# First-layer products and second-layer transposes placed anew in a fused two-layer spectral graph network

## The edit

In the front: `BESIDE` goes from 58 to 56, and the work of the graphs beside the reflections starts four reflections later, where the wait for the weights now stands. Three of the four W1 products go before the row products of a reflection, the fourth behind them. Every fourth sweep of the rounds gets no graphs, and the six pivots' sweeps get three each; a graph's stages now span 13 ticks, so two graphs overlap by one tick, and some Sturm steps are moved by one to three ticks.

In the tail: a second-layer item now transposes h (four transposes), multiplies by `W1`, copies the result out (`hw1`), and then makes one product with `U`; ScalarE's copy of the transposed h comes between the second and the third exponential instead of after the fourth. The product of Z's `x2` with `UTI` moves ahead of Y's key, and `W2` of X behind the transposes of Z's softmax. VectorE takes phi before gp in every step, the second half of the softmax's scaling after phi where X is a first-layer item, and `probT` before `x2`.

```diff
@@ -171,6 +171,7 @@
         SLOTS = 8
         hw, hwo = sb("hw", N, SLOTS, HID), sb("hwo", N, 4, HID)
+        hw1 = sb("hw1", N, 2, HID)
         negm, ssq, vare, rstd = (sb(n, N, 4) for n in ("negm", "ssq", "vare", "rstd"))
         xs = sb("xs", N, SLOTS, DIN)
@@ -234,16 +235,23 @@
                 yield divmod(t, QS), (None, None, None)
-        BESIDE = N // 2 - 2
+        LATE = 4
+        BESIDE = (N - 2 - LATE) // 2 - 1
         AHEAD = 16 * (GRAPHS // SLOTS)
+        def beside_sweeps(k):
+
+            before = min(k, ROUNDS * SWEEPS_ROUND)
+            if k < ROUNDS * SWEEPS_ROUND and k % SWEEPS_ROUND == SWEEPS_ROUND - 1:
+                return []
+            first = BESIDE + 3 * (k - before // SWEEPS_ROUND)
+            return [g for g in range(first, first + 3) if g < GRAPHS]
+
         def beside_sweep(k, g):
-            for place in range(3):
-                graph, i = BESIDE + 3 * k + place, g - (15 + 12 * place)
-                if graph < GRAPHS and 0 <= i < 12:
-                    return graph, i
-            return None, None
+            for place, graph in enumerate(beside_sweeps(k)):
+                if 0 <= g - (15 + 12 * place) < 13:
+                    yield graph, g - (15 + 12 * place)
         def bank(graph):
@@ -357,32 +365,37 @@
                 last.then_inc(S["phT"], 1)
-            def times_W1(g):
+            def times_W1(g, part):
                 pe.wait_ge(S["phTs"], g + 1)
-                for c in range(NC):
+                for c in part:
                     last = mm(b_f[0:N, bank(g):bank(g) + HID], aggT[:, g % 2, c * N:(c + 1) * N], w[0]["W1"][:, c, :],
                               start=(c == 0), stop=(c == NC - 1))
-                last.then_inc(S["phw"], 1)
-
-            pe.wait_ge(S["wloaded"], 16 * WLOADS)
+                if NC - 1 in part:
+                    last.then_inc(S["phw"], 1)
+
             for k in range(N - 2):
                 i = k % 2
...
                 pe.wait_ge(S["xcol"], k + 1)
                 mm(p_bc[0:N, 0:2], xh[:, i, 0:1].to_broadcast([N, N]), xh[:, i, :], start=True, stop=True).then_inc(S["norm2"], 1)
-                if k % 2 and k >= 3:
-                    turned_over(k // 2 - 1)
-                elif k % 2 == 0 and k >= 4:
-                    times_W1(k // 2 - 2)
+                j, half = (k - LATE) // 2, k % 2
+                if k == LATE:
+                    pe.wait_ge(S["wloaded"], 16 * WLOADS)
+                if half and j >= 1:
+                    turned_over(j - 1)
+                elif not half and j >= 2:
+                    times_W1(j - 2, range(0, 3))
                 pe.wait_ge(S["vcol"], k + 1)
...
                 mm(p_t[0:N, k:N], v, ident[0:N, k:N], start=True, stop=True).then_inc(S["rowV"], 1)
                 mm(p_o[0:N, 0:N], v, Qt, start=True, stop=True).then_inc(S["rowQ"], 1)
-
-            times_W1(BESIDE - 1)
+                if not half and j >= 2:
+                    times_W1(j - 2, range(3, NC))
+
+            times_W1(BESIDE - 1, range(NC))
             pe.wait_ge(S["diagin"], 1)
             mm(p_bc[0:N, 0:3 * N], ones[0:N, 0:N], diag6[:, 0:3 * N], start=True, stop=True).then_inc(S["diagrow"], 1)
@@ -426,11 +439,11 @@
                 if g == 8 and k:
                     spread(k - 1)
-                graph, stage = beside_sweep(k, g)
-                if stage == 4:
-                    turned_over(graph)
-                if stage == 7:
-                    times_W1(graph)
+                for graph, stage in beside_sweep(k, g):
+                    if stage == 3:
+                        turned_over(graph)
+                    elif stage == 7:
+                        times_W1(graph, range(NC))
                 if r is None:
                     continue
@@ -443,14 +456,14 @@
                 if seg + 1 < SEGS and i in (7, 27):
                     less_diagonal(r, seg + 1, i // 20)
-                if seg and i == 13 + late:
+                if seg and i == (16 if seg < SEGS else 13 + late):
                     pe.wait_ge(S["agreed"], n)
                     counts(seg - 1, range(HALF, LEAF)).then_inc(S["counted"], 1)
...
                     pe.wait_ge(S["agreed"], n)
                     neighbours(seg, 0, HALF)
-                if seg < SEGS and i == 32:
+                if seg < SEGS and i == 33:
                     if seg == 0:
                         pe.wait_ge(S["cntread"], r + 1)
@@ -515,8 +528,7 @@
                     reached(pe, "phi", base, X - 2)
                     for c in range(NC):
-                        last = mm(b_a[:, c * N:(c + 1) * N], h[:, X % 2, c * 128:(c + 1) * 128], U[:, :],
-                                  start=True, stop=True)
+                        last = transpose(b_a[:, c * N:(c + 1) * N], h[:, X % 2, c * 128:(c + 1) * 128], ident[0:N, 0:N])
                     last.then_inc(S["agg"], 1)
                 if on(base, Y):
@@ -529,9 +541,9 @@
                     reached(pe, "key", base, X - 2)
                     for c in range(NC):
-                        last = mm(b_h[0:HID, 0:N], w[1]["W1"][:, c, :], aggT[:, X % 2, c * N:(c + 1) * N],
+                        last = mm(b_h[0:N, 256:256 + HID], aggT[:, X % 2, c * N:(c + 1) * N], w[1]["W1"][:, c, :],
                                   start=(c == 0), stop=(c == NC - 1))
-                    last.then_inc(S["h1p"], 1)
+                    last.then_inc(S["hw1p"], 1)
                 if first:
@@ -545,10 +557,14 @@
                     mm(b_a[0:HID, :], w[layer(Y)]["pT"][:, :], x2[0:N + 1, Y % 4, :], start=True,
                        stop=True).then_inc(S["phip"], 1)
-                if on(base, X):
-
-                    reached(pe, "h1", base, X)
-                    mm(b_c[0:N, :], h1[:, X % 2, :], w[layer(X)]["W2"][:, :], start=True, stop=True).then_inc(S["x2p"], 1)
+                if last_layer:
+
+                    reached(pe, "hw1", base, second(X))
+                    mm(b_h[0:HID, 0:N], hw1[:, X % 2, :], U[:, :], start=True, stop=True).then_inc(S["h1p"], 1)
+                if on(base, Z):
+
+                    reached(pe, "x", base, Z - 1)
+                    mm(b_u[0:N, :], UTI[:, :], x2[0:N, Z % 4, :], start=True, stop=False)
                 if on(base, Y):
@@ -564,6 +580,10 @@
                                              prob[:, Z % 2, c, half * 128:(half + 1) * 128], ident[:, :])
                         last.then_inc(S["pt"], 1)
+                if on(base, X):
+
+                    reached(pe, "h1", base, X)
+                    mm(b_c[0:N, :], h1[:, X % 2, :], w[layer(X)]["W2"][:, :], start=True, stop=True).then_inc(S["x2p"], 1)
                 if on(base, Y):
@@ -572,11 +592,6 @@
                                   start=True, stop=True)
                     last.then_inc(S["valp"], 1)
-                if on(base, Z):
-
-                    reached(pe, "x", base, Z - 1)
-                    mm(b_u[0:N, :], UTI[:, :], x2[0:N, Z % 4, :], start=True, stop=False)
-                if on(base, Y):
                     reached(pe, "key", base, Y)
@@ -640,19 +655,20 @@
                 act.wait_ge(S["norm2"], k + 1)
                 A(scr[:, 0:1], p_bc[0:N, 0:1], ACT.Sqrt, bias=scr[:, 15:16]).then_inc(S["norm"], 1)
-                g = k // 2
-                if k % 2:
-                    if g < BESIDE:
-                        mean(g)
-                    if g >= 1:
-                        turned(g - 1)
-                    if g < BESIDE:
-                        squares(g)
+                j, half = (k - LATE) // 2, k % 2
+                if half:
+                    if 0 <= j < BESIDE:
+                        mean(j)
+                    if j >= 1:
+                        turned(j - 1)
+                    if 0 <= j < BESIDE:
+                        squares(j)
                 else:
-                    if g >= 1:
-                        centred(g - 1)
-                    if g >= 2:
-                        scaled(g - 2)
+                    if j >= 1:
+                        centred(j - 1)
+                    if j >= 3:
+                        scaled(j - 3)
+            scaled(BESIDE - 2)
             scaled(BESIDE - 1)
@@ -689,30 +705,30 @@
                 elif g == 14:
                     unit_root(k)
-                graph, stage = beside_sweep(k, g)
-                if stage == 0:
-                    mean(graph)
-                elif stage == 1:
-                    squares(graph)
-                elif stage == 2:
-                    centred(graph)
-                elif stage == 5:
-                    turned(graph)
-                elif stage == 9:
-                    scaled(graph)
+                for graph, stage in beside_sweep(k, g):
+                    if stage == 0:
+                        mean(graph)
+                    elif stage == 1:
+                        squares(graph)
+                    elif stage == 2:
+                        centred(graph)
+                    elif stage == 6:
+                        turned(graph)
```

(73 more changed lines are left out.)

## The program it belongs to

```python
_, U = jnp.linalg.eigh(Ln)                       # Ln: 120 x 120, from adj
def layer(h, ...):                               # h: (B, 120, 512)
    agg = jnp.einsum('vn,bvd->bnd', U, h)        # U^T h
    x = jax.nn.relu(agg @ W1 + b1) @ W2 + b2     # W1: 512 x 128, W2: 128 x 512
    g_x = maxpool2(conv(x, g_w, g_b))
    theta_x, phi_x = conv(x, th_w, th_b), maxpool2(conv(x, ph_w, ph_b))
    f = softmax(theta_x^T @ phi_x)               # 512 x 256 for each graph
    w_y = batchnorm(conv(f @ g_x, wo_w, wo_b))
    z = w_y + x
    return jnp.einsum('nv,bvd->bnd', U, z) + z
for L in (0, 1):
    x = x + layer(jnp.maximum(layernorm(x), 0.0), params[L])
```

## The kernel as it stood

| | |
|---|---|
| median of 3 runs | 3911.8 us (3906.65 to 3912.52) |
| profiled execution, time | 3902.69 us |
| profiled execution, span | 3900.9 us |
| TensorE busy | 3425.3 us (88%) |
| VectorE busy | 2491.8 us (64%) |
| ScalarE busy | 1535.1 us (39%) |
| GpSimd busy | 845.6 us (22%) |
| from 1265 us on: TensorE busy | 2567.11 of 2635 us |
| from 1046 to 1187 us (pivots' sweeps): TensorE and VectorE busy | 14.22 and 127.44 of 141 us |

### One profiled run, no edit

How to read it: one execution, slowest core, us unless ns; L and a number is a source line. 1 busy time by engine, 2 the same in 40 slices (tenths; PEclk the granted TensorE clock), 3 DMA queues, 4 the chain that set the end, 5 groups by cost and what they waited for, 6 DMA issues and landing times.

```text
span 3900.9 us, 54965 instructions
## 1 busy us (share of the span) xinstructions
PE 3425.3 (88%) x14702; PEld 2239.8 (57%) x14702; DVE 2491.8 (64%) x10221; ACT 1535.1 (39%) x4531; POOL 845.6 (22%) x2145
## 2 busy tenths in 40 slices
PE   5788868887703999999999999999999999999998
PEld 4677745555401666565666565665656665656665
DVE  6777788878897555555555555555555555555555
ACT  2444434444400434434444434444344444344433
POOL 0000024434330221112222122212121212121211
PEclk8555577778755999999999999999999999999999
DMA  3111111111100010111001111001110101100010
GB/s 84 39 39 42 39 33 42 40 41 43 38 1 1 21 27 20 31 33 29 27 20 29 29 35 27 20 27 32 29 32 20 27 26 33 34 20 27 22 30 16
DMA packets 93598, 117.34 MB, mean 30 GB/s; under 512 B 13887, under 2 KB 46723, under 8 KB 93299
## 3 DMA queue, kind: packets, MB, share of 16 engines
q1 hardware_dynamic: 93299, 113.89, 10.7%
HBM read 74.53 MB, written 39.32 MB: 29 GB/s over the span
## 4 chain that ended last, share of the span: by engine, by line
PE 54%; DVE 24%; ACT 12%; issue 7%; SPq 1%; DVEq 0%; POOL 0%; DMA 0%; ACTq 0%; POOLq 0%
PE ps_f L586 11%; ACT sb_prob L752 9%; DVE sb_nmax L1522 7%; PE ps_f L564 6%; PE ps_u L578 6%; PE ps_f L364 4%; PE ps_h L557 4%; PE ps_h L532 4%; PE ps_c L551 3%; PE ps_a L546 3%; PE ps_w L572 3%; DVE sb_phi L1505 2%; ACT sb_aggT L759 2%; PE ps_w L400 1%; PE ps_h L381 1%
## 5 line engine op out<-in xcount | busy, mean ns | idle before, releaser
L898 POOL TENSOR_TENSOR sb_prob<-sb_prob,sb_rinv 128x512 f32<-128x512 f32 x256 | 394.6, 1541 | 2121.7 <-DVE sb_rinv L1494 2121.7
L752 ACT ACTIVATE sb_prob<-ps_f,sb_nmax 128x256 f32<-128x256 f32 x1024 | 470.8, 472 | 799.3 <-DVE sb_nmax L1522 799.3
L1522 DVE TENSOR_REDUCE sb_nmax<-ps_f 128x4 f32<-128x1024 f32 x256 | 313.5, 1225 | 598.4 <-PE ps_f L586 598.4
L586 PE MATMUL ps_f<-sb_key,sb_x 121*128 121x256 f32 x2048 | 484.1, 379 | 0.0
L586 PEld LDWEIGHTS ps_f<-sb_key,sb_x 121*128 121x128 f32 x2048 | 387.0, 189 | 166.1 <-issue 97.1
L766 ACT ACTIVATE sb_key<-ps_h 121x256 f32<-121x256 f32 x256 | 98.1, 383 | 525.5 <-PE ps_h L557 525.5
L1517 DVE COPY sb_probT<-ps_f 128x512 f32<-128x512 f32 x256 | 177.1, 692 | 164.1 <-PE ps_f L564 164.1
L1529 DVE SCALAR_TENSOR_TENSOR sb_xs<-ps_u,sb_ushift,sb_xs 120x512 f32<-120x512 f32 x256 | 192.3, 751 | 138.3 <-PE ps_u L595 138.3
L551 PE MATMUL ps_c<-sb_W,sb_h 128*120 128x512 f32 x512 | 276.0, 620 | 2.1 <-ACT sb_h L762 2.1
L564 PE MATMUL ps_f<-sb_tab_ident,sb_prob 128*128 128x128 f32 x2048 | 265.7, 273 | 3.4 <-POOL sb_prob L898 3.4
L525 PE MATMUL ps_e<-sb_x,sb_gT 121*128 121x512 f32 x512 | 264.0, 597 | 0.8 <-DVE sb_x L1512 0.8
(11 more groups left out here) (476 smaller groups left out, 6405.8 us busy)
## 6 DMA issues: line engine op xcount, KB each, us to landing
sb_xs<-in_x_dram SPq DMA_DIRECT2D x256, 240.0 KB, 3.0
out_dram<-sb_xs SPq DMA_DIRECT2D x128, 240.0 KB, 2.5
hw_dram<-sb_hwo SPq DMA_DIRECT2D x128, 60.0 KB, 1.6
sb_hw<-hw_dram SPq DMA_DIRECT2D x128, 60.0 KB, 2.2
sb_W<-in_L_gnn_W_dram SPq DMA_DIRECT2D x4, 256.0 KB
sb_b<-in_L_gnn_b_dram SPq DMA_DIRECT2D x2, 240.0 KB
sb_tab_own<-tab_own_dram SPq DMA_DIRECT2D x1, 225.0 KB
sb_tab_notown<-tab_notown_dram SPq DMA_DIRECT2D x1, 225.0 KB
```

The costliest lines, as they stand in the source:

```text
L586: last = mm(b_f[:, c * NPOOL:(c + 1) * NPOOL], x2[0:N + 1, Y % 4, c * 128:(c + 1) * 128], key[:, Y % 2, :], start=True, stop=True)
L752: last = A(prob[:, Z % 2, c, :], b_f[:, c * NPOOL:(c + 1) * NPOOL], ACT.Exp, bias=nmax[:, Z % 2, c:c + 1], accum_out=rsum[:, Z % 2, c:c + 1])
L898: P.tensor_tensor(prob[:, Z % 2, :, 0:128], prob[:, Z % 2, :, 0:128], rinv[:, Z % 2, :].unsqueeze(2).to_broadcast([128, ROWCH, 128]), ALU. ...
L1522: reduce(nmax[:, Y % 2, :], b_f[:, :].rearrange("p (k m) -> p k m", m=NPOOL), AX.X, ALU.max, negate=True).then_inc(S["nmax"], 1)
```

## Forecast, written ahead of the run

The tail from about 1260 us was taken as bound by a nearly full TensorE, its work plus waits. Savings 64 + 25 + 9 + 12 + 22 - 5 = 127 us, taken as 122, gave 3790 us, range 3745 to 3835.

## Timing with the edit

Faster: a run takes 5.8% less time than it did.

The median fell from 3912.16 us (3906.65 to 3913.32, 4 runs) to 3684.61 us (3680.5 to 3687.3, 4 runs): a ratio of 0.942, 95% interval 0.9404 to 0.9436. The profiled executions have spans of 3900.9 and 3682.9 us, 218.0 us apart; the other 9.5 us come from the profiled execution of before, which at 3902.69 us was faster than its median.

A forecast was written before the change was run, and what follows sets the result against it.

The forecast's parts named there:

- the first-layer steps: Tail, 128 steps: x2·UTI put where the key's product waits for phi closes that gap; net 0.2 us each, 25 us.
- the second-layer steps: Tail, 128 steps: fewer TensorE passes, a shorter wait for aggT and filled gaps save 0.5 us each, 64 us.
- TensorE's wait for ScalarE's copy: Second-layer steps: the 0.27 us wait for aggT shrinks as the copy follows two exponentials, but some 0.15 us remains.
- the wider W1 product: Second-layer steps: wider W1 moving data gives back 0.06 us, beside about 0.22 for the new product with U.
- small gaps around the key's product: Second-layer steps: the U-product moved ahead of the key fills the wait for phi and pipeline gaps of about 0.3 us.
- strongest way to a slower kernel: Second-layer steps: longer chain exposed, 0.8 us times 128, 102 us lost against 63 won elsewhere, 3950 us; slower given 0.04.
- a collision that didn't come: First-layer steps: with the gap closed, transposes meet GpSimd's 1.54 us product about 0.25 us before it ends.
- Rounds: Front, six rounds: VectorE waits 41.9 us for counts behind first-layer products; with none there, 22 us are saved.
- The wait for the weights ahead of the first reflection: Front: TensorE waits 10.36 us for weights it does not use; its own column needs some, so 9 us saved.
- W1 in two parts in the reflections: Front: every second reflection waits 0.36 us for its row product behind W1; about 0.25 us times 56, 12 us saved.
- The graphs in the pivots' sweeps: End of the front, pivots' sweeps: eighteen products there cost 5 us.

## Looking back

### Why the prediction was wrong in size

The kernel became 227.5 us faster (3912.2 to 3684.6 us), where 122 were forecast. The direction was right, and each stage moved the way that was forecast; three terms were too small, by 50, 16 and 18 us, and one of them, the first-layer steps, had its cause wrong too.

**The main cause, and the main miss: the second-layer steps.** They fell from 11.13 to 10.24 us, 0.89 us each, 114 us in 128; the prediction put 0.5 us and 64. The whole tail alone, put back, costs 157.7 us of the 227.5. The step that failed is the price of TensorE's wait for ScalarE's copy (`aggT`) of the step's first product, which the product with `W1` reads. The prediction took it at the 0.27 us in brackets, and left 0.15 of it standing after the change, so 0.12 us of gain. Between the matmuls' starts of the kernel before one reads more:

```profile
2457.26 1.03 PE L525 MATMUL ps_e<-sb_x,sb_gT 121*128 121x512 f32 x2
...
2457.92 0.58 ACT L759 ACTIVATE sb_aggT<-ps_a 128x480 f32<-128x480 f32 x1
...
2458.56 1.15 PE L532 MATMUL ps_h<-sb_aggT,sb_W 128*128 128x120 f32 x8 [0.27 <-ACT sb_aggT L759]
```

The product L525 holds the next one up for 0.87 us when nothing has to be waited for (the same pair shows that after the change, and also with the old products and only the copy and the engines' orders new); here it is 1.30, so the wait was 0.43 us, and it went entirely: 55 us in 128 steps, the largest single part. The rest of the 0.89: the transposes save 0.47 us against the product with U (0.88 to 0.41 us, start to start) and the product with U behind W1 gives 0.21 back, so 0.26 net where the prediction had 0.15, since the wider W1 product cost nothing; and small gaps around the key's product went, some 0.18 us where the prediction had about 0.3. It said that the product of x2 with `UTI`, moved ahead of the key, fills them. With the old products put back and that move kept they are there again (0.95 and 0.53 us from UTI to the key and on to the transposes, against 0.86 and 0.44), so that move alone does not.

That the copy's place is the hinge is shown by putting it alone back behind the four exponentials: the step then takes 11.15 us, as before the change, and the kernel 3797.0 us. All that the shorter products save is then spent waiting. Put back alone, the old products cost less: the step takes 10.67 us and the kernel 3737.8. And the new, longer chain (transpose, copy, W1, copy, U, relu, W2) is hidden by TensorE's new order, in which UTI stands ahead of the key and W2 behind the softmax's transposes: with both at their old places the step takes 10.95 us and the kernel 3771.3, as W2 then waits 0.62 us for relu. So the exposure of that chain, which the prediction gave as its strongest way to a slower kernel, was real, and the new order answers it; which of the two moves does was not separated. The three losses, 0.91 us with the late copy, 0.43 with the old products and 0.71 with the old order, add up to 2.05 and not to 0.89: they are not shares of the gain.

**First-layer steps: the right gap, the wrong reason, and a collision that didn't come.** The prediction said that the key's wait for phi closes because the product of x2 with UTI stands ahead of the key, and that the transposes then meet GpSimd's scaling too early; net 0.2 us, 25 us. Measured: 9.42 to 9.10 us, 0.32 each, 41 us. With TensorE's old order the first-layer step still takes 9.09 us; with VectorE's old order, scaling ahead of phi, it takes 9.42 and the kernel 3730.1 us. So VectorE's order is the cause and the moved product is not: W2 or UTI serves there alike, if phi is first in VectorE's queue. The gap closed in the main, not wholly: the key starts 1.00 us after UTI, where it was 1.29 after W2 and 0.86 in second-layer steps. The collision didn't come, and by the rows that is because GpSimd's scaling, no longer beside VectorE's, fell from 1.54 to 1.04 us: at 1.54, which the prediction took as fixed, it would have ended 0.25 us after the transposes' weight load began (2427.18 + 1.54 against 2428.47). No run holds it at 1.54 in the new order.

**Rounds.** 22 us were forecast from emptying each round's last sweep; 40.1 came. With the graphs put back into the last sweeps (and out of the pivots' sweeps) the rounds are 23.5 us longer, between 22 and 29 by the spread of the traces: that term was about right. The prediction priced the moved Sturm steps at nothing, and the other 16.6 us or so lie in what that run leaves in place: the moved ticks, and the stages drawn apart. Some 13 of them are in the 18 sweeps that always had graphs (388.8 us before, 373.8 to 375.9 in the seven traces with the new front). Which of the moved steps gives them was not separated.

**What held.** The wait for the weights ahead of the first reflection: 9 us forecast, 8.9 measured in the traces. W1 in two parts in the reflections: 12 and 12.8, where VectorE's wait for the row product fell from 24.0 us in 75 times to 8.2 in 43. The granted clock is no rival here: the reflections took 478.0 to 478.5 us in all seven traces with the new front, at a clock of 0.55 to 0.62, and 491.3 before at 0.57. But no run puts W1 alone back, and the graphs' later start is in the same stretch. The graphs in the pivots' sweeps: +5 forecast, +4.2 measured, though at one place and not spread: the sweeps keep their 22.0 us from root to root, and the cost is at the end of the last, where ScalarE's square root stands behind the last graph's copies, which wait for TensorE. The timeline after, at that place:

```profile
1140.91 0.37 ACT L651 ACTIVATE sb_hwo<-ps_f,sb_rstd 120x128 f32<-120x128 f32 x1 [2.15 <-PE ps_f L372]
1141.18 0.21 ACT L677 ACTIVATE sb_csr<-sb_cs 8x30 f32<-8x30 f32 x1
...
1143.25 0.17 DVE L1140 TENSOR_TENSOR sb_zc<-ps_u,sb_Zl 120x15 f32<-120x15 f32 x1 [5.08 <-PE ps_u L433]
```

VectorE waits 5.08 us for that root's product, and waited 1.06 before:

```profile
1200.88 0.17 DVE L1115 TENSOR_TENSOR sb_zc<-ps_u,sb_Zl 120x15 f32<-120x15 f32 x1 [1.06 <-PE ps_u L420]
```

### What to carry to other kernels

Price a wait on TensorE from the start of one matmul to the start of the next, less what the same pair takes when nothing is waited for; the idle time in brackets leaves out part of it (0.27 against 0.43 us here, 0.74 against 0.91 with the late copy). Shorter work on a nearly full engine is worth nothing by itself if the engine then waits for another's queue: look for the place in that queue (here a 0.58 us copy behind four exponentials) before counting passes. A move that is meant to fill a wait should be put back alone before it gets the credit: in the first-layer steps it was another engine's order that did it. When such parts are undone one at a time, expect losses that don't add up to the gain.

### What the runs showed of the hardware

GpSimd's scaling of a 128x512 float32 tile takes 1.54 us when VectorE's scaling, also on two tensors in SBUF, starts beside it, and 1.04 us when VectorE reduces from PSUM meanwhile; putting VectorE's order back brought the 1.54 back in all 256 instances (1.538 to 1.547 us). VectorE's own instruction took 0.69 us where it began just ahead of GpSimd's, and 0.74 us where it began in the last 0.20 us of it. The Trainium skill, "SBUF — State Buffer", section "Who interferes with whom", says that a VectorE instruction with two SBUF inputs and a GpSimd instruction that reads SBUF contend for one shared port pair, that the one issued first has it and the other blocks, and that `tensor_reduce` stays out of it on this chip. The trace agrees on who contends and who does not. The sizes are smaller than a whole block: GpSimd lost 0.50 us where 0.64 of VectorE's instruction were left, as that began 0.05 us earlier, and VectorE lost 0.05 where 0.20 of GpSimd's were left.

TensorE was recorded busy for 2592.9 of 2682 us from 1218 us to the end before (97%), and 160 us still came out of that stretch, of which the lighter work makes up only some 33 (0.26 us in 128 steps). The recorded times overlap: L525 stands with 1.03 us, while the next matmul can start 0.87 us after it, and so 0.43 us of wait shows as 0.27. The Trainium skill, "Perfetto Trace Analysis", section "Identifying the Most-Contended Engine", says that matmul busy time is not a good measure of how near a kernel is to its limit, because pipelined matmuls look smaller in the trace. The trace agrees that it misleads; here, though, the matmuls look longer than they hold the engine, and busy time hides waits.
